# Attention with an unrolled TensorE stream and strip products side by side, tokenising in seven groups

### Which function is being tuned?

```python
# x: (64, 3, 224, 224), txt: (64, 77, 192)
def tok(x, weight, bias):                      # 16 x 16 patches, 14 x 14 of them per image
    t = sqrt(max(sum(x * x, channel) + 1, 1e-6))
    t_new = sqrt(sum(max(t, 1) ** 2, patch) - 255)
    z = concat([t_new, patch_pixels]) @ weight.T + bias        # 769 -> 191
    return concat([sqrt(sum(z * z) + 1), z])                   # (64, 196, 192)

def attn(x):                                   # 12 heads of 16, 273 tokens
    q, k, v = split_heads(x @ w_qkv + b_qkv)
    a = einsum('bihd,bjhd->bhij', q, k) * scale
    a[i, i] = -inf for every token but the first
    return softmax(a) @ v @ w_proj + b_proj

h = concat([tok(x), txt], axis=1)              # (64, 273, 192)
h = h + attn(layernorm(h))
h = h + ffn(layernorm(h))                      # 8 experts, top 2, with a layer norm of its own
```

### What does the change do?

Five things are changed. Tokenising takes 7 groups of 128 rows (2 patch rows of all 64 images) in place of 8 groups of 112 rows; loads and stores are cut into one DMA per patch row (and colour). In attention TensorE's 68 steps are written out in a straight line, while the other engines keep their loop. The strip unit `e` issues its four products first and then its four masks. The DMAs that put the rows of negated maxima into the query stack go from ScalarE's queue to SyncE's, ahead of the spreads. The unit order changes (`e0` before the second head, `m1` one head later), VectorE takes the statistics after the third head and not after the seventh, and GpSimd normalises ahead of the residual sum.

```diff
 def tokenize
-    IMG = 8
-    R = IMG * NP
-    G = B // IMG
+    BANDS = 2
+    R = BANDS * B
+    G = NP // BANDS
...
-                images = x[bass.ds(g * IMG, IMG)].rearrange("i c (hp f) w -> c hp i (f w)", f=P16)
                 for c in range(Cin):
-                    sp.dma_start(pix[p][:, c, :], images[c]).then_inc(pix_in[p], 16)
+                    for b in range(BANDS):
+                        band = x[:, c].rearrange("i (hp f) w -> hp i (f w)", f=P16)[bass.ds(g * BANDS + b, 1)]
+                        sp.dma_start(pix[p][b * B:(b + 1) * B, c, :], band.rearrange("a i w -> (a i) w")
+                                     ).then_inc(pix_in[p], 16)
...
 def attend
-    BEFORE = [["t0"], ["m1"], ["s0"], ["q0"], ["o0"], ["o1", "o2"], ["x0"], ["n0", "n1"], ["s1"], ["p0"], ["x1"],
+    BEFORE = [["t0"], ["e0"], ["s0", "m1"], ["q0"], ["o0"], ["o1", "o2"], ["x0"], ["n0", "n1"], ["s1"], ["p0"], ["x1"],
               ["v1"]]
-    AFTER = [["t1"], ["e0"], ["x2"], ["e1"], ["q1"], ["q2"], ["q3"], ["m0"], ["v0"], ["e2"], ["s2"], ["p1"]]
+    AFTER = [["t1"], [], ["x2"], ["e1"], ["q1"], ["q2"], ["q3"], ["m0"], ["v0"], ["e2"], ["s2"], ["p1"]]
...
-    TOP_AT, STATS_AT, SPLIT_FROM = 1, 6, 7
-    HIGH_AT, M1_AT, M0_AT = 1, 2, 8
+    TOP_AT, STATS_AT, SPLIT_FROM = 1, 2, 7
+    HIGH_AT = 1
...
 SyncE
+            def minus_max(image, a):
+                n, k, r = image
+                sp.wait_ge(m_ready[a], n + 1)
+                for row, m in ((KROWS, m_hi), (KROWS + 1, m_lo)):
+                    dst = q_st[r][row:row + 1, a * H // 2:(a + 1) * H // 2, 0:NT]
+                    dma(dst, m[a][:, 0:NT], m_in[r][a])
...
+                if st_.core is not None:
+                    minus_max(st_.core, 1)
+                if st_.maxima is not None:
+                    minus_max(st_.maxima, 0)
                 if st_.front is not None:
                     n, k, r = st_.front
                     wait(sp, st_ready, H * (n - R + 1))
...
 GpSimd
                 if st_.maxima is not None:
                     widen(1, st_.maxima)
+                if st_.next is not None:
+                    normalise(st_.next, st_)
                 if st_.finish is not None:
...
-                if st_.next is not None:
-                    normalise(st_.next, st_)
                 if st_.core is not None:
                     mask_self(1, st_.core)
...
 TensorE
                     for i in range(HG):
-                        strip = wb[i * STRIP:(i + 1) * STRIP]
-                        pe.matmul(strip[:, 0:NT], q_st[r][0:KROWS, HG * j + i, MAIN:PAD],
+                        pe.matmul(wb[i * STRIP:(i + 1) * STRIP, 0:NT], q_st[r][0:KROWS, HG * j + i, MAIN:PAD],
                                   k_st[r][0:KROWS, HG * j + i, 0:NT], start=True, stop=False)
-                        last = pe.matmul(strip[:, MAIN:NT], ident_bf[0:LAST, 0:STRIP], neg_diag[0:LAST, 1, 0:LAST],
-                                         start=False, stop=True)
+                    for i in range(HG):
+                        last = pe.matmul(wb[i * STRIP:(i + 1) * STRIP, MAIN:NT], ident_bf[0:LAST, 0:STRIP],
+                                         neg_diag[0:LAST, 1, 0:LAST], start=False, stop=True)
...
-            steps(pe, step)
+            for s in range(NI + R):
+                step(Step(s // R, s % R))
...
 ScalarE
-            def minus_max(image, a):
...
-                    if h == M1_AT and st_.core is not None:
-                        minus_max(st_.core, 1)
-                    if h == M0_AT and st_.maxima is not None:
-                        minus_max(st_.maxima, 0)
```

More of the change, by code:

```diff
@@ L127, in tokenize @@
     CH = Cin * 2
-    LOADED = 8 * Cin
-    assert R <= 128 and G % 2 == 0 and G >= 4 and P16 * P16 == 256
+    LOADED = 8 * Cin * BANDS
+    assert R <= 128 and NP % BANDS == 0 and G % 2 == 1 and G >= 5 and P16 * P16 == 256
     ident = sb_const["ident"]
@@ L190, in _ @@
                     load_group(g, p)
+            sp.wait_ge(gathered, (G - 2) * NP)
+            sp.wait_ge(sq_done, (G - 2) * NP)
+            load_group(G - 1, 0)
         @block.tensor
@@ L235, in _ @@
                 group(2 * pair + 1, 1, False)
+            group(G - 1, 0, False)
         @block.vector
@@ L270, in group @@
                         if w == 1 and not first:
-                            dve.wait_ge(stored[p], 8 * g - 8 * p)
+                            dve.wait_ge(stored[p], 8 * BANDS * (g - p))
                         dve.wait_ge(prod_ready, n)
@@ L281, in _ @@
             group(1, 1, False, False)
-            with nc.Fori(1, G // 2 - 1, engines=[dve.engine], hint_back_edge=True) as pair:
+            with nc.Fori(1, G // 2, engines=[dve.engine], hint_back_edge=True) as pair:
                 group(2 * pair, 0, False, False)
                 group(2 * pair + 1, 1, False, False)
-            group(G - 2, 0, False, False)
-            group(G - 1, 1, False, True)
+            group(G - 1, 0, False, True)
         @block.scalar
@@ L331, in group @@
                 act.wait_ge(zt_done, g + 1)
-                rows = tokens[bass.ds(g * IMG, IMG)].rearrange("i (hp wp) e -> hp i (wp e)", wp=NP)
-                act.dma_start(rows, tok[p][:].rearrange("r w e -> r (w e)")).then_inc(stored[p], 16)
+                for b in range(BANDS):
+                    rows = tokens.rearrange("i (hp wp) e -> hp i (wp e)", wp=NP)[bass.ds(g * BANDS + b, 1)]
+                    act.dma_start(rows.rearrange("a i w -> (a i) w"),
+                                  tok[p][b * B:(b + 1) * B].rearrange("r w e -> r (w e)")).then_inc(stored[p], 16)
             act.wait_ge(pix_in[0], 2 * LOADED)
@@ L340, in _ @@
             group(1, 1, False, False)
-            with nc.Fori(1, G // 2 - 1, engines=[act.engine], hint_back_edge=True) as pair:
+            with nc.Fori(1, G // 2, engines=[act.engine], hint_back_edge=True) as pair:
                 group(2 * pair, 0, False, False)
                 group(2 * pair + 1, 1, False, False)
-            group(G - 2, 0, False, False)
-            group(G - 1, 1, False, True)
+            group(G - 1, 0, False, True)
             for p in range(2):
-                act.wait_ge(stored[p], 8 * G)
+                act.wait_ge(stored[p], 16 * BANDS * len(range(p, G, 2)))
 def attend(nc, ctx, sems, sb_const, tokens, txt, w_qk, b_qk, w_v, b_v, scale, w_proj, b_proj, mixed):
```

### What does the profiler show before the change?

One profiled execution on the slowest core, in us unless ns is written; L12 is line 12 of the kernel. 1 busy time (PEld: TensorE's weight loads), 2 busy tenths in 40 slices (PEclk: granted clock), 3 DMA queues, 4 the chain that ended last, 5 costly groups with the idle time before them and its releaser, 6 DMA issues. The chain is left out here.

```text
span 4160.5 us, 96149 instructions
## 1 busy us (share of the span) xinstructions
PE 3789.1 (91%) x29983; PEld 2904.9 (70%) x29983; DVE 2855.7 (69%) x6614; ACT 2020.3 (49%) x3838; POOL 1846.6 (44%) x2133
## 2 busy tenths in 40 slices
PE   5986899999999999999999977999999999999998
PEld 4986566555555555555555536888888888888887
DVE  2554566656566666666666637888888888888886
ACT  4653344444444444444444435555555555555554
POOL 0001454444454444444444423555555555555554
PEclk9998799989999999999999988999999999999999
DMA  6562554444444344533444421000000000000000
GB/s 142 139 168 42 63 70 57 65 63 58 56 64 67 56 56 60 68 58 56 64 66 57 61 42 44 21 13 20 13 20 13 20 13 20 13 20 13 20 13 15
DMA packets 273012, 206.89 MB, mean 50 GB/s; under 512 B 25424, under 2 KB 269200, under 8 KB 269200
## 3 DMA queue, kind: packets, MB, share of 16 engines
q1 hardware_dynamic: 268704, 193.08, 28.2%
q10 hardware_dynamic: 4080, 10.48, 0.8%
HBM read 85.65 MB, written 36.47 MB: 29 GB/s over the span
## 5 line engine op out<-in xcount | busy, mean ns | idle before, releaser
L1017 DVE TENSOR_REDUCE a_mx<-a_sm 128x2 f32<-128x546 f32 x768 | 555.6, 723 | 555.5 <-PE a_sm L785 539.8
L1323 POOL TENSOR_TENSOR m_zl<-m_z,m_z_top 128x448 fp32r<-128x448 f32 x312 | 464.7, 1490 | 668.5 <-DVE m_z_top L40 668.5
L1376 PE MATMUL m_hid<-m_x_st,m_down_st 128*128 128x448 f32 x3120 | 699.1, 370 | 0.4 <-issue 0.4
L854 ACT ACTIVATE a_p<-a_st 128x546 f32<-128x546 f32 x768 | 478.3, 623 | 429.7 <-PE a_st L782 277.6
L1376 PEld LDWEIGHTS m_hid<-m_x_st,m_down_st 128*128 128x128 f32 x3120 | 566.4, 190 | 41.1
L1456 ACT CAST m_zh<-m_z_top 128x896 fp32r<-128x896 f32 x312 | 294.6, 944 | 550.7 <-DVE m_z_top L40 550.7
L1218 PE MATMUL m_up_ps<-m_up_low,m_zh 128*112 128x192 f32 x2496 | 461.0, 266 | 78.0 <-POOL m_zl L1323 73.5
L1449 ACT ACTIVATE m_z<-m_hid,m_downb 128x448 f32<-128x448 f32 x624 | 384.4, 636 | 165.8 <-PE m_hid L1376 164.7
L1218 PE MATMUL m_up_ps<-m_up_high,m_zl 128*112 128x192 f32 x2496 | 449.3, 261 | 0.0
L1218 PE MATMUL m_up_ps<-m_up_high,m_zh 128*112 128x192 f32 x2496 | 449.1, 262 | 0.0
L1218 PEld LDWEIGHTS m_up_ps<-m_up_low,m_zh 128*112 128x112 f32 x2496 | 353.4, 178 | 115.5 <-DVE m_acc L1634 96.7
(11 more groups left out here) (170 smaller groups left out, 7170.5 us busy)
## 6 DMA issues: line engine op xcount, KB each, us to landing
a_qst<-a_parts SPq DMA_DIRECT2D x384, 102.4 KB, 4.2
a_kst<-a_parts SPq DMA_DIRECT2D x384, 102.4 KB, 5.0
t_pix<-x SPq DMA_DIRECT2D x24, 1568.0 KB
m_h<-mixed_scratch SPq DMA_DIRECT2D x39, 336.0 KB, 3.2
out<-m_y SPq DMA_DIRECT2D x39, 336.0 KB, 2.9
mixed_scratch<-a_ho SPq DMA_DIRECT2D x64, 192.0 KB
tokens_scratch<-t_tok ACTq DMA_DIRECT2D x8, 1176.0 KB
a_hf<-tokens_scratch SPq DMA_DIRECT2D x64, 96.0 KB
```

Source lines behind the costliest of these rows:

```text
L854: nc.scalar.activation(prob[h // HG][:, h % HG], st[:, :, 0:NT], ACT.Exp).then_inc(exp_done, 1)
L1017: nc.vector.tensor_reduce(mx[:, :, h], sm[:, :, 0:NT], AX.X, ALU.max).then_inc(max_done, 1)
L1323: nc.gpsimd.tensor_tensor(z_low[e % 2][:, 1, :], z[e % 2][:, 1, :], z_top[e % 2][:, 1, :], ALU.subtract).then_inc(z_low_rest, 1)
L1376: last = pe.matmul(o, left[:, i, :], right[:, j, :], start=(i == 0), stop=(i == NL - 1))
```

### How fast was the old version?

| what | value |
| --- | --- |
| median of 3 runs | 4162.53 us |
| profiled execution, its own time | 4162.26 us |
| its span | 4160.5 us |
| TensorE busy | 3789.1 us, 91% |
| VectorE busy | 2855.7 us, 69% |
| ScalarE busy | 2020.3 us, 49% |
| GpSimd busy | 1846.6 us, 44% |

### What was predicted before the run?

TensorE was taken as the bound where the change acts. Unrolling 192, strips 110 and tokenising 25 summed to 327 us saved; the forecast given was 3845 us, range 3760 to 3965, with 0.95 for faster by over 0.2%.

### Did it help?

Change in run time: -2.8%.

The changed kernel took 4045.36 us (median of four runs, 4041.58 to 4047.82) beside 4160.5 us for the kernel before, a ratio of 0.9721 with a 95% interval of 0.9706 to 0.9735. It is 115 us faster by these medians, 116 by the spans of the two profiled executions.

A forecast was written before the change was run, and what follows sets the result against it.

The forecast's parts named there:

- The new orders: Attention: the changed orders were said only to move work that has slack; nothing was counted for them.
- Unrolling, 192 us: TensorE's attention loop: 52 steps were to fall from 32.6 to 28.9 us each when written out, saving 192 us.
- Strips, 150 us of TensorE and 110 counted: Four products then four masks: 0.8 us saved, three times a step, 64 steps; 110 counted as some becomes waits for VectorE.
- The maxima rows, counted at nothing: Moving the DMAs of the maxima rows was said only to move work that has slack; nothing was counted.
- Tokenising, 25 us: Tokenising: one of eight 41 us groups goes, the others' transposes and loads grow; about 25 us saved.
- The slower side: Attention: moved rows or orders make TensorE wait each step, halving its clock; some 6 us a step, near 4330; slower: 0.03.

### Why was the prediction right in direction and wrong in size?

The kernel became 115 us faster, 4160.5 to 4045.4 us, against a forecast of 3845 with a range of 3760 to 3965. The main cause of the shortfall is that VectorE's statistics were moved ahead of the load that they read: with that load issued one step earlier and nothing else changed the kernel took 3877.0 us, 168 us less. The main cause of the gain is the strip products side by side, as far as the runs tell: taken out of the kernel with the early load they cost 225 of its 283 us, but they were not taken out of the changed kernel itself. Tokenising gave some 34 us of the 115.

- **"The new orders only move work that has slack; I count nothing for them": this step failed.** The statistics of the next image's tokens went from the seventh head of a step to the third, while SyncE still issued the load at the head of the same step. In a step of the kernel before they began 17.5 us after the last load was issued, and in 1,500 us VectorE never waited for the tokens. In the changed kernel the loads left from 1488.94 to 1490.74, and VectorE stood from 1492.14 to 1495.66 for them; in the 1,500 us these waits came to 161.7 us, and TensorE's waits for row maxima, the longer of which stand behind them, rose from 28.4 to 146.7 us. The load issued one step earlier took the wait away. The work moved was 1.2 us of VectorE, and its inputs had an arrival time that I never read.
- **The moves depend on each other.** With the statistics alone put back the kernel took 4248.6 us, slower than before: GpSimd's normalisation then waits for them (314.4 us in 1,500), and the residual sum, which the change put behind the normalisation, stands with it ahead of the mask for which TensorE waits (119.7 us, where it was 11.1). With the statistics put back and the normalisation moved behind that mask it took 3867.9 us. So the normalisation ahead of the mask needs the early statistics, and the early statistics need the early load; the change took two of the three steps.
- **Unrolling, 192 us: this term failed.** I read all the difference between 28.9 us a step ahead of the loop and 32.6 in it as the loop's. The 32.6 came from the longest of the 13 turns; over all 52 steps it is 31.9, and the same working gives 155 us. TensorE written out alone gave some 34 us (4143.4 beside 4180.1), about the size of its pauses at the loop's back edge, where one turn ends and the next begins (33.7 us in the 1,500 us that hold most of the loop). Its steps began at 28.9 us there too and settled at 30.8 to 33.3 without a loop, so the 28.9 is not what a straight line gives. The half-clock stretch that I had put down to the pause stayed: 13.5 us at a clock of 0.50, where a wait of 0.89 us for VectorE stood. And with the tokens early (their load issued one step earlier), the kernel took 3871.9 us with TensorE in its loop and 3877.0 with TensorE written out: there it is worth nothing.
- **Strips, 150 us of TensorE and 110 counted: right in mechanism, mis-sized, and it hung on the order.** A unit went from 1.39 to 0.43 us, so 0.96 x 192 = 184 us of TensorE's time. Alone in the old order it gave 22 us (4158.4 beside 4180.1): waits for row maxima and masks rose to 73.8 and 53.4 us in 1,500, from 28.4 and 11.1, and the clock fell from 0.92 to 0.87. In the kernel with early tokens, taking the strips back cost 225 us (4102.3 against 3877.0), more than TensorE's own time; the clock there is 0.98 with them and 0.92 without, at the same busy time. So the strips paid ten times as much in the new order with early tokens as in the old one. Which of the moves it takes was not separated.
- **The maxima rows, counted at nothing: no run put them back alone.** Neither they nor the order of the units was tried by itself. Of TensorE's waits in the 1,500 us the profile lists none for these rows.
- **Tokenising, 25 us: near.** Attention begins 33.7 us earlier. In the six profiled kernels with seven groups it begins at 368.9 to 374.4 us, in the three with eight at 404.3 to 408.2.
- **The slower side** was priced as a wait in each step that halves the clock for a stretch like one of 11.5 us, some 6 us a step, to 4330 (6 us in 64 steps on top of 3845 are 4229). Such waits came, two in each step and 2.9 us together, but a step took 29.7 us where it takes 26.9 with the tokens early: 2.8 us, with 4 us at a clock of 0.57 behind the longer wait of the step shown. So they ate more than half of the gain and not all. With the statistics late, a wait of 2.7 us a step went with a clock of 0.83 and steps of 33.3 us, 6.4 more than the 26.9: there the feared price came. What separates the two is not shown.

The 3845 lies near what the kernel can do with the wait taken away (3877), but that is luck. The sum of 327 leads to 3835 and not 3845, and its terms were others: the unrolling's 192 us were worth 34 or nothing, and the strips' 110 were worth 225.

### What carries over to other kernels?

Before a use is moved ahead in its engine's queue, read when its input lands: issue time and landing of the DMA, not only who waits for it now. When one engine's stream is shortened, see whether the engines that feed it can follow: here the gain of the strips turned into waits and a lower clock until the orders had changed too. Test such changes together and apart, since the unrolling and the strips alone gave 34 and 22 us, and the whole, with the load issued early, about 290. Don't book all that is slower inside a loop to the loop.

### What did the runs show of the hardware?

- Half clock can follow a short wait of TensorE for another engine, and the length of the wait doesn't tell for how long. With TensorE written out alone, 13.5 us at a clock of 0.50 began at a wait of 0.89 us, in one step of four. In the changed kernel a wait of 2.67 us had 4 us at 0.57 behind it; with the statistics late, one of 2.76 us had 17.0 us at 0.50. With the load issued early, waits of 0.94 and 0.93 us (at 1465.5 and 1492.2) lay in a stretch from 1441 to 1518 us with a clock of 1.00. What decides was not settled. The Trainium skill, "TensorE: Matmul & The Clock Gate", section "Loop structure matters more than you think", has it that VectorE's work on a result does not break TensorE's warmth (its full clock) where the next matmuls follow at once; here the next matmuls had to wait for VectorE, and the traces show the half clock at some of these waits and not at others.
- The pause at TensorE's back edge (up to 3.9 us, 33.7 us in 1,500) went when TensorE was written out, but with the loop kept, in the new order with early loads, only waits of up to 0.8 us were left. What in the order takes it away was not tried.
- Product, mask, product, mask into four strips took 1.39 us, and the same eight instructions sorted by kind 0.43 us. The Trainium skill, "TensorEngine Tiling (Array Packing)", section "Key Properties", says that a change of tiling mode drains TensorE; if a product of 96 rows and a mask of 17 rows count as two modes, the old order changed mode each time. The trace of the kernel before fits that: behind a full-width product of 96 rows the mask of 128 rows starts 0.13 us later (1515.51 and 1515.64), behind a strip's product the mask of 17 rows 0.22 us later (1515.97 and 1516.19). No run here told it from the order of products and masks within one strip.
